# Starting the first block on what it reads, ending the last block without a next one, and new orders for the preparation

**Profiler page.** How to read it: one execution, slowest core, us unless ns; L and a number is a source line. 1 busy time by engine, 2 the same in 40 slices (tenths; PEclk the granted TensorE clock), 3 DMA queues, 4 the chain that set the end, 5 groups by cost and what they waited for, 6 DMA issues and landing times.

```text
span 1847.5 us, 37420 instructions
## 1 busy us (share of the span) xinstructions
PE 1793.8 (97%) x13746; PEld 1241.9 (67%) x13746; DVE 1391.4 (75%) x2859; ACT 1223.8 (66%) x2582; POOL 306.4 (17%) x270
## 2 busy tenths in 40 slices
PE   4878999999999999999999999999999999999998
PEld 2336767676766768676766758677666757676675
DVE  6987867869586877868586877958676776858686
ACT  7967848576574848666584847666584857657483
POOL 0000212203030212203021221203021220303021
PEclk9999999999999999999999999999999999999999
DMA  8111223121312222131312322131322213121222
GB/s 326 69 69 47 58 58 81 32 81 39 81 47 61 78 47 76 41 79 41 89 47 58 81 44 76 36 78 47 85 53 58 81 34 74 43 81 47 64 75 58
DMA packets 217581, 125.74 MB, mean 68 GB/s; under 512 B 179662, under 2 KB 180790, under 8 KB 216886
## 3 DMA queue, kind: packets, MB, share of 16 engines
q1 hardware_dynamic: 216870, 122.30, 25.0%
q10 hardware_dynamic: 528, 1.05, 0.2%
HBM read 72.18 MB, written 8.65 MB: 44 GB/s over the span
## 4 chain that ended last, share of the span: by engine, by line
PE 90%; DVE 5%; DMA 1%; ACT 1%; issue 1%; SPq 1%; DVEq 1%; ACTq 0%
PE bank L910 88%; DMA big<-in_L_ffn_W_down_dram 1%; DVE wug L624 1%; DVE wi L666 1%; PE bank L728 1%; PE bank L729 0%; DVE big L509 0%; ACT big L460 0%; DVE wo L675 0%; SPq L873 0%; PE bank L717 0%; DVE wd L509 0%; DVE big L510 0%; ACT wi L464 0%; PE bank L732 0%
## 5 line engine op out<-in xcount | busy, mean ns | idle before, releaser
L910 PE MATMUL bank<-pair,wug 128*128 128x256 f16 x6144 | 699.8, 273 | 0.0
L910 PEld LDWEIGHTS bank<-pair,wug 128*128 128x128 f16 x6144 | 596.3, 98 | 90.3 <-issue 3.4
L910 PE MATMUL bank<-wd,h 128*128 128x512 f16 x1536 | 360.3, 379 | 0.0
L1183 POOL TENSOR_TENSOR state<-state,dec 128x512 f32<-128x512 f32 x64 | 84.2, 1325 | 1066.2 <-ACT neg L1098 805.4
L910 PEld LDWEIGHTS bank<-wd,h 128*128 128x128 f16 x1536 | 149.1, 98 | 160.5 <-DVE h L1241 0.2
L1230 DVE SCALAR_TENSOR_TENSOR pair<-pair,conv 128x256 f32<-128x256 f32 x384 | 193.2, 548 | 78.8 <-ACT pair L1046 68.9
L910 PE MATMUL bank<-wi,pair 128*128 128x512 f16 (+1 forms) x1152 | 201.6, 330 | 3.1 <-DVEq L1343 3.1
L910 PE MATMUL bank<-pair,wi 128*128 128x256 f16 x1536 | 172.9, 273 | 0.0
L1112 ACT ACTIVATE Mx<-Mx,cs_own 128x128 f32<-128x128 f32 x512 | 162.2, 388 | 8.2 <-DMA Mx<-cs_rows 7.6
L910 PEld LDWEIGHTS bank<-wi,pair 128*128 128x128 f16 x1152 | 101.5, 99 | 98.0 <-issue 3.9
L910 PEld LDWEIGHTS bank<-pair,wi 128*128 128x128 f16 x1536 | 149.9, 98 | 16.9
(11 more groups left out here) (253 smaller groups left out, 2715.9 us busy)
## 6 DMA issues: line engine op xcount, KB each, us to landing
Mx<-cs_rows SPq DMA_DIRECT2D x128, 256.0 KB, 3.7
pair<-in_L_attn_u_dram SPq DMA_DIRECT2D x17, 512.0 KB, 3.6
Mx<-in_L_attn_u_dram SPq DMA_DIRECT2D x16, 512.0 KB, 3.8
out_dram<-Mx SPq DMA_DIRECT2D x16, 512.0 KB, 2.8
big<-in_L_ffn_W_down_dram SPq DMA_DIRECT2D x2, 2048.0 KB, 18.1
wug<-in_L_attn_in_proj_w_dram SPq DMA_DIRECT2D x2, 2048.0 KB, 13.4
pair<-in_L_ffn_W_gate_dram SPq DMA_DIRECT2D x4, 1024.0 KB, 5.3
pair<-in_L_ffn_W_up_dram SPq DMA_DIRECT2D x3, 1024.0 KB, 16.9
```

What stands on the lines that cost most here:

```text
L910: ins = nc.tensor.matmul(out, lhsT, rhs, start=first and n == 0, stop=last and n == len(pairs) - 1)
L1183: pool.tensor_tensor(half, half, bcast(dec3[:, 2, c, 8 * hf:8 * hf + 8], HD), ALU.mult).then_inc(state_faded, 1)
```

**Timings so far.**

| what | before |
|---|---|
| time, median of three runs | 1848.21 us |
| the profiled execution | 1849.32 us, span 1847.5 us |
| TensorE (PE) busy | 1793.8 us, 97% |
| VectorE (DVE) busy | 1391.4 us, 75% |
| ScalarE (ACT) busy | 1223.8 us, 66% |
| part of the chain that ended last in TensorE's products of the blocks (L910) | 88% |
| first product of the first block starts | 162.34 us |
| last transpose of the first x issued; median from issue to landing | 157.65 us; 2.5 us |
| TensorE's last product ends | 1842.21 us |
| residual load of the last block issued | 1839.00 us |

**Reference program.**

```python
def reference(...):
    xn = layernorm(x)
    return x + attn(xn) + ffn(xn)

def attn(u):                                   # heads 16 x 64, state 64
    z, x, B, C, dt = split(u @ in_proj_w)      # 1024, 1024, 64, 64, 16
    x = silu(causal_conv1d(x, conv_weight, conv_bias))      # 4 taps
    k, q = elu(B) + 1, elu(C) + 1
    dt = softplus(dt + dt_bias); a = exp(-dt * exp(A_log))
    y = ssd_chunked(q, k, x, a) + D_param * x  # decayed attention and a running state
    y = y * rsqrt(mean(y * y) + 1e-6) * norm_scale * silu(z)
    return y @ out_proj_w

def ffn(x):                                    # 512 -> 2048 -> 512
    x = fwht(x * SU_ug) / 64
    x = silu(x @ W_gate.T * s_gate) * (x @ W_up.T * s_up)
    x = fwht(x * SU_dp) / 64
    return x @ W_down.T * s_down
```

**Change tried.** Preparation: the second group of the up projection (nat1) is loaded before the first half of the down projection (dn0), and the orders of TensorE, ScalarE and VectorE are new lists of the same steps, but for ScalarE's step pk, which was only a wait and now stands at its readers. First block: TensorE waits for the split input projection, for the last copy of the preparation and for the transposed x, no longer for all five engines to report the preparation done; banks that the preparation used last, and the first two feed-forward products, wait for the last store of it, and the output product waits for wo. Last block: no next x is loaded, normalized, split or transposed; in every block the final sum waits for the down products only at the half that they close; and the last output is stored in two halves of 256 KB, each after its sum.

```diff
@@ PREP_PE @@
...
-T12 nb4 T13 nb5 T14 H12 H13 T15 T16 fs4 T17 H14 H15 T18 T19 H16 H17 T20 H18 H19 T21 fs5 H20 H21 T22 T23 T24
-H22 fs6 H23 T25 T26 H24 T27 H25 fs7 T28 H26 H27 T29 pk H28 T30 H29 T31 H30 H31 T32 T33 H32 T34 H33 T35 H34 T36
...
+nb4 H11 T14 fs3 nb5 T15 H12 H13 T16 H14 fs4 H15 T17 H16 T18 H17 T19 T20 H18 H19 fs5 T21 T22 H20 H21 T23 H22
+T24 T25 H23 T26 fs6 H24 H25 fs7 T27 T28 H26 H27 T29 T30 H28 pk H29 T31 H30 T32 H31 T33 H32 T34 H33 T35 H34 T36
...
@@ PREP_ACT @@
-sq0 nq0 dsc0 T0 T1 dsc1 sq1 T2 H0 dsc2 T3 H1 dsc3 dsq0 dsq1 T4 T5 H2 dsq2 dsq3 H3 H4 T6 T7 sq2 nq1 T8 T9 H5 H6
-nq2 nq3 H7 T10 T11 sq3 H8 nq4 H9 nq5 H10 T12 T13 sq4 H11 H12 T14 T15 wi0 wi1 H13 T16 T17 H14 H15 wi2 wi3 T18
...
+T0 sq0 T1 nq0 sq1 H0 T2 H1 T3 dsc0 dsc1 dsq0 dsc2 dsc3 T4 T5 dsq1 dsq2 H2 dsq3 H3 T6 H4 T7 H5 sq2 nq1 T8 T9 H6
+nq2 sq3 T10 nq3 H7 T11 nq4 H8 nq5 H9 H10 T12 T13 H11 sq4 wi0 T14 T15 H12 H13 wi1 T16 H14 T17 wi2 H15 wi3 T18
...
@@ PREP_DVE @@
 PREP_DVE = """
-bb0 bb1 fs0 db00 H0 bb2 fs1 H1 nb0 db01 bb3 H2 db10 H3 H4 db11 fs2 nb1 H5 bb4 H6 nb2 H7 db20 nb3 fs3 H8 nb4 H9
-H10 nb5 ws H11 bb5 H12 fs4 wi0 wi1 H13 H14 H15 wi2 wi3 db21 H16 H17 H18 H19 bb6 fs5 bb7 H20 db30 H21 fs6 H22
-H23 H24 H25 fs7 pk H26 H27 db31 wo0 wo1 H28 H29 H30 wo2 H31 wo3 wo4 wo5 wo6 wo7 H32 H33 H34 H35 H36 lna H37
-lnb lnc H38 H39 xl0 xl1 H40 H41 H42 H43 H44 H45 H46 H47
+bb0 bb1 fs0 H0 H1 fs1 bb2 db00 db01 nb0 bb3 H2 db10 H3 H4 db11 H5 H6 nb1 db20 nb2 bb4 fs2 nb3 H7 db21 nb4 H8
+H9 nb5 ws H10 fs3 H11 wi0 fs4 H12 H13 wi1 H14 bb5 wi2 H15 wi3 fs5 H16 H17 bb6 H18 H19 H20 db30 bb7 H21 fs6 H22
+H23 db31 H24 fs7 H25 H26 pk H27 wo0 H28 wo1 H29 wo2 H30 wo3 wo4 H31 H32 wo5 wo6 wo7 H33 H34 H35 H36 H37 lna
+lnb lnc H38 xl0 H39 H40 H41 xl1 H42 H43 H44 H45 H46 H47
 """.split()
 PREP_SP = """
-wo1 dn0 nat1 dn2 nat2 nat3 in nat4 nat5 nat6 nat7 wo2
+wo1 nat1 dn0 nat2 dn2 nat3 in nat4 nat5 nat6 nat7 wo2
 """.split()
 
 
@@ -445,6 +445,7 @@
                             dst, sc = wug[:, a, 0, g * 512:(g + 1) * 512], su_scale[:, g, a:a + 1]
                         else:
                             a = n - UG_UNITS
+                            act.wait_ge(all_scales, 1)
                             dst, sc = wd[:, a, 0, :], down_store[:, a:a + 1]
                         nc.scalar.activation(dst, banks[2 + n % 4][:, :], ACT.Copy, scale=sc).then_inc(hw_high, 1)
                     elif k == "wi":
@@ -463,9 +464,8 @@
 
                         nc.scalar.activation(wi_flat[:, (KD - 1) * 2 * DPROJ:(KD - 1) * 2 * DPROJ + FF].bitcast(BF16), down_nat[:, n, :], ACT.Square,
                                              scale=float(FF) ** 0.5, accum_out=nsq[:, 32 + n:33 + n]).then_inc(down_squared, 1)
-                    elif k == "pk":
+                    elif k == "wo":
                         act.wait_ge(all_scales, 1)
-                    elif k == "wo":
                         act.wait_ge(wo_loaded, 16)
                         act.wait_ge(mixed_used, 2 * GR)
                         nc.scalar.activation(wo[:, n, 0, :], wo_nat[:, n, :], ACT.Copy, scale=wo_store[:, n:n + 1]).then_inc(wo_high, 1)
@@ -818,6 +818,10 @@
         def number(at):
             return at[0] if len(at) == 1 else 10 * at[0] + at[1]
 
+        def down_closes(j):
+
+            return PE_STEPS.index(f"D{KF - 1}") > PE_STEPS.index(f"O{j}")
+
         def position(step):
             return ring[RING.index(step) % BANKS]
 
@@ -828,9 +832,11 @@
         def _(sp):
             sp.wait_ge(prepared, 5)
 
-            def body(i, following, first=False):
+            def body(i, first=False, last=False):
                 for s in SP_STEPS:
                     k, at = kind(s), index(s)
+                    if last and k in ("xin", "xd"):
+                        continue
                     if k == "store":
                         if not first:
                             sp.wait_ge(out_ready, i * NT)
@@ -851,7 +857,7 @@
                         sp.wait_ge(v_turned[2], (i + 1) * 2 * 16)
                         sp.sem_inc(turns, 1)
                         sp.wait_ge(v_turned[3], (i + 1) * 2 * 16)
-                        sp.dma_start(xin[:, :, :], x_v[following]).then_inc(x_loaded, 16)
+                        sp.dma_start(xin[:, :, :], x_v[i + 1]).then_inc(x_loaded, 16)
                     elif k == "res":
                         sp.wait_ge(ring_filled, (i + 1) * NR + filled("itr11"))
                         sp.dma_start(res[:, :, :], x_v[i]).then_inc(res_loaded, 16)
@@ -880,29 +886,29 @@
 
             sp.sem_inc(out_stored, 16)
             for i in range(NBLOCKS):
-                body(i, (i + 1) % NBLOCKS, first=i == 0)
-            sp.wait_ge(out_ready, NBLOCKS * NT)
-            sp.dma_start(out_v[NBLOCKS - 1], res[:, :, :]).then_inc(out_stored, 16)
-            sp.wait_ge(x_loaded, 16 * (NBLOCKS + 1))
-            sp.wait_ge(out_stored, 16 * (NBLOCKS + 1))
-            sp.wait_ge(xT_loaded, 4 * 16 * (NBLOCKS + 1))
+                body(i, first=i == 0, last=i == NBLOCKS - 1)
+            for j in range(NT):
+                sp.wait_ge(out_ready, (NBLOCKS - 1) * NT + j + 1)
+                sp.dma_start(out_v[NBLOCKS - 1][:, j, :], res[:, j, :]).then_inc(out_stored, 16)
+            sp.wait_ge(out_stored, 16 * (NBLOCKS + 2))
 
         @block.tensor
         def _(pe):
             for s, k in ((ug_filled, KF), (h_used, KF)):
                 pe.sem_inc(s, k)
-            pe.wait_ge(prepared, 5)
+            pe.wait_ge(wi_split, 1)
+            pe.wait_ge(wt_copied, UNITS)
 
             def bank(i, s):
 
                 prior, ago = before(s)
+                if ago > i:
+                    if RING.index(s) % BANKS >= 2:
+                        pe.wait_ge(hw_stored, UNITS)
+                    return position(s)
                 reader, count = (act_emptied, NR_ACT) if RING_READER[kind(prior)] == "act" else (dve_emptied, NR_DVE)
                 pe.wait_ge(reader, (i + 1 - ago) * count + emptied(prior))
                 return position(s)
-
-            def down_closes(j):
-
-                return PE_STEPS.index(f"D{KF - 1}") > PE_STEPS.index(f"O{j}")
 
             def products(out, pairs, first=True, last=True):
 
@@ -933,7 +939,10 @@
                         ins.then_inc(ring_filled, 1)
                     elif k == "F":
                         c = number(at)
-                        pe.wait_ge(h_whole, (i + 1) * KF + c - 1)
+                        if i == 0 and c < 2:
+                            pe.wait_ge(hw_stored, UNITS)
+                        else:
+                            pe.wait_ge(h_whole, (i + 1) * KF + c - 1)
                         for n, col in enumerate((FF + c * P, c * P)):
                             ins = products(ug[c % 2][:, n * TB:(n + 1) * TB],
                                            [pq for a in range(KD) for pq in three(lambda u: wug[:, a, u, col:col + P], lambda u: xnT[:, a, u, :])])
@@ -1001,6 +1010,7 @@
                     elif k == "O":
                         c = at[0]
                         pe.wait_ge(yT_loaded[c], (i + 1) * 4 * 16)
+                        pe.wait_ge(wo_split, CX)
                         products(acc[c][:, :], [pq for a in range(CX) for pq in three(lambda u: yT[c][:, a, u, :], lambda u: wo[:, a, u, :])],
                                  first=False, last=not down_closes(c)).then_inc(acc_filled, 1)
 
@@ -1141,7 +1151,7 @@
                         if c == 1 and hf == 1:
                             act.wait_ge(yT_loaded[0], (i + 1) * 4 * 16)
                         nc.scalar.activation(by_tile(y_hi[c][hf]), y[c][hf], ACT.Copy).then_inc(y_high, 1)
-                    elif k == "xh":
+                    elif k == "xh" and i < NBLOCKS - 1:
                         act.wait_ge(dve_emptied, (i + 1) * NR_DVE + emptied("itr11"))
                         high_xn(act, i, at[0])
 
@@ -1318,13 +1328,13 @@
                             dve.wait_ge(yT_loaded[0], (i + 1) * 4 * 16)
                         dve.wait_ge(y_high, (i + 1) * 4 + 2 * c + hf + 1)
                         nc.vector.tensor_tensor(by_tile(y_lo[c][hf]), y[c][hf], by_tile(y_hi[c][hf]), ALU.subtract).then_inc(y_split, 1)
-                    elif k == "xl":
+                    elif k == "xl" and i < NBLOCKS - 1:
                         low_xn(dve, i, at[0])
-                    elif k == "lna":
+                    elif k == "lna" and i < NBLOCKS - 1:
                         norm_sums(dve, i)
-                    elif k == "lnb":
+                    elif k == "lnb" and i < NBLOCKS - 1:
                         norm_root(dve)
-                    elif k == "lnc":
+                    elif k == "lnc" and i < NBLOCKS - 1:
                         norm_apply()
                     elif k == "fin":
                         if not first:
@@ -1332,8 +1342,9 @@
 
             def final_sum(i):
                 dve.wait_ge(res_loaded, i * 16)
-                dve.wait_ge(h_used, (i + 1) * KF)
                 for j in range(NT):
+                    if down_closes(j):
```

(21 more changed lines are left out.)

**Outcome.** The edit hardly moved the run time (-0.25%).

The changed kernel takes 1844.87 us (median of 12 runs, 1842.01 to 1846.52) against 1849.05 us (12 runs of the kernel before beside it, 1847.84 to 1850.84): a ratio of 0.9975, with a 95% interval of 0.9967 to 0.9982. That is 4.2 us less, where 7.8 had been forecast, and 0.7 us above the range.

The account below looks back on a forecast made before the run. TensorE was taken to bound the sixteen blocks and VectorE the preparation. Gains of 4 + 1 + 1.3 + 1.5 = 7.8 us off 1848.2 gave 1840.4 us, range 1836.0 to 1844.2.

Parts of the forecast that it names:

- early load, 4 us, and 1 us for stalls that the new orders close: Preparation: second up-projection group near 17 instead of 22.28 us, VectorE keeping 4 us; new orders may save 1 us more.
- The 1 us for stalls: Preparation: short stalls that the new engine orders may close, counted as 1 us.
- Handover: Preparation to first block: without awaiting all engines, the first block starts about 161 instead of 162.34 us, saving 1.3 us.
- End: Last block: residual there before TensorE ends, first half stored early, so the end is near 1846 instead of 1847.5, saving 1.5.
- the norm work taken from the last block: Last block: the removed norm work was claimed to be off TensorE's path; no gain was counted for it.
- The way to a slower kernel that the forecast named: Preparation: down butterflies behind a late-loaded third mixing step make VectorE wait, adding some 12 us, then 1852; slower 0.03.

**Why the prediction was wrong.**

The forecast was 1840.4 us with a range of 1836.0 to 1844.2; the measured time is 1844.87. The direction was right, the size wrong: the largest of the four terms and the 1 us beside it brought nothing, and the two others came out 2.5 us larger than forecast. That the miss is no greater is owed to these two, and so in part luck.

**Main cause of the measured gain: the first block's start and the last block's end.** With the four old preparation lists and all the rest of the change the kernel took 1844.67 us beside 1849.98 for the kernel before (ratio 0.9974, interval 0.9964 to 0.9984); the whole change has 0.9975. Of these 5.3 us the last block's part alone brought 2.0 (1848.00 us) and the first block's waits 3.3. With one of these waits put back, that of the first use of each bank for VectorE's count, the kernel took 1848.22 us.

**The step that failed: "early load, 4 us, and 1 us for stalls that the new orders close".** The forecast had the second up-projection group 5 us sooner, and VectorE did get it 5.24 us sooner (17.04 against 22.28 us). It then let VectorE keep most of that lead because ScalarE is only half busy from 97 us on. But the lead was gone long before: VectorE's fourth mixing step, with the same steps ahead of it in both lists, starts at 40.40 us, against 40.51 before. Between the two places VectorE has no wait of 0.3 us or more in the kernel before; in the changed kernel it has five, of 2.48 and 0.31 us for ScalarE's high parts, 0.57 for TensorE, 0.57 for ScalarE's scaling and 0.92 for TensorE, 4.85 in all. Three things share the stretch from 14 to 35 us. ScalarE works with hardly a gap from 14.34 (its squares now stand ahead of its scaling, which starts at 24.58 instead of 19.68). The loads keep the DMA engines full at its start (share 1.01 to 1.04 between 14 and 26 us in either order): moving one 1 MB group ahead of 2 MB delayed ScalarE's start on the latter by 2.4 us (21.71 with the new load order alone, 19.27 with the old one). And in the kernel with the squares cut the second down load lands at 29.8, which held ScalarE up as soon as the latter had less to do. With the load order changed alone the kernel took 1847.06 us, 2.4 more than with the old one; with the engine lists changed alone 1845.86; with 3 us of ScalarE's squares left out of the changed kernel 1846.46.

The 1 us for stalls didn't come either: from the fourth mixing to the last store, the kernels with the new lists took 120.6 to 124.9 us, those with the old ones 119.2 to 121.0. A wait of 13.47 us on one engine was read as time to be had, where it was only the place at which a shared stretch showed. Idle time 60 us further on didn't repay it: a difference of 1.05 us at the fourth mixing between two profiles of the new lists was still 1.04 at 151 us. The forecast also took what VectorE leaves idle between 20 and 60 us in the kernel before for mostly drains; 2.28 of those 4.01 us are the end of that same wait.

The Trainium skill has a rule on the loads, in DMA: Bandwidth & Descriptors, section Issuing engines are not separate DMA queues: transfers started from different engines share the same 16 DMA engines and interleave. In the changed kernel the mean share of the 16 engines is 1.03 in the windows of 20 to 30 and 30 to 40 us, at 404 and 408 GB/s, so there an order of loads only chooses who waits. SyncE issues nearly all of them, so no run here shows what a second issuing engine would do.

**What came with the new lists instead is scatter.** From the fourth mixing to the last store, six profiles with the old engine lists took 119.2 to 121.0 us. Four with the new ones took 120.6, 122.3, 122.6 and 124.9 us (the last with the squares left out). Two profiles with the same new lists, the changed kernel and the one with the wait for five reports, are equal to 0.1 us until 35 us, with a pause of TensorE of 3.70 and 3.69 us just before; then one has a granted clock of 0.69 and the other 0.83 between 30 and 40 us, two Hadamard products take 1.92 us (35.79) against 1.10 (35.41), and the fourth mixing starts at 40.40 against 39.35. That 1.05 us is still there in VectorE's store at 151 us (151.13 against 150.09), and another 1.7 us joins it behind that (last store 162.67 against 159.94), where the granted clock of 150 to 160 us is 0.83 against 1.00. The times spread accordingly: from lowest to highest 4.5 to 6.4 us for the four kernels with the new engine lists (4.5 for the changed kernel), 0.9 to 3.0 us for the six with the old ones. The mean granted clock of the twelve runs of the changed kernel points the same way: 0.994 to 0.997 in the eight up to 1845.20 us, 0.992 and 0.993 in the four above. That the clock is the cause of the spread, and not the other way round, is argued from the one pair of profiles and not shown; why the old lists lose less wasn't tried.

**Handover, forecast 1.3 us: right place, the dear wait not named and the clock left out; 3.3 between the medians.** The forecast put the first product's start down to the wait for all engines and saw 1.57 us between the last store (160.77) and the first product (162.34). It missed two things. First, which wait: with the wait for the five reports alone put back, beside the old lists, the kernel took 1843.61 us, so its cost doesn't show in the time (0.7 us in the trace); with the first use of the banks waiting again for VectorE's count, it took 1848.22, 3.6 more than with neither. That count is given behind VectorE's own wait for the reports and a drain, so TensorE starts 1.57 us after the last store, and 0.18 behind the reports alone. Second, the clock. After 3.08 us of idleness TensorE had a granted clock of 0.66 between 162 and 166 us, that is, part of the time the lower of its levels (1.2 of 2.4 GHz), and its first 96 products took 11.0 us; after 1.70 us of idleness the clock stayed at 1.00, and they took 9.5. So 1.5 us of the gain is clock, and about 1.7 the earlier start (160.90 with the old lists against 162.61 with the last block's part alone). In the kernel before, the first 24 products show the clock: 3.02 us against 1.66. The Trainium skill says in TensorE: Matmul & The Clock Gate, section HAM oscillation — how this bites in real kernels, that TensorE falls back to its lower clock in a long enough wait between groups of matmuls, and starts the next group on it; these two traces agree, one pause on each side.

**End, forecast 1.5 us: right mechanism, measured 2.0.** The forecast had the residual in time, and half a sum and half a store at the end. With the last block's part alone TensorE ends at 1842.60 (before 1842.21), and the span ends 3.2 us behind it instead of 5.3. The half store takes 2.0 us from issue to landing, where 2.4 had been estimated from 2.8 for the whole. The forecast's own parts already gave more than its 1.5: 1842.21, 0.7 to sum and 2.4 to store make 1845.3, 2.2 us under 1847.5, and not 1846. That the norm work taken from the last block is off TensorE's path was right.

**Sum.** Forecast 5 + 1.3 + 1.5; measured about 0 + 3.3 + 2.0 = 5.3 with the old lists. With the new ones the medians give 4.2; the difference of 1.1 us lies within the intervals of the two ratios. The profiled executions add up with no rest, since from the first product on kq (behind the first 96 products) to TensorE's last one each takes 1669.1 to 1669.2 us:

| kernel | last store ends | from there to the first product on kq | TensorE's end to the span's end | span |
|---|---|---|---|---|
| before | 160.77 | 12.3 | 5.3 | 1847.5 |
| last block's part alone | 161.04 | 12.4 | 3.2 | 1845.8 |
| changed, old lists, banks' counts awaited | 160.00 | 12.4 | 3.3 | 1844.9 |
| changed, old lists, five reports awaited | 159.95 | 9.5 | 3.3 | 1841.9 |
| changed, old lists | 161.46 | 8.8 | 3.3 | 1842.7 |
| changed, only the load order new | 162.71 | 8.8 | 3.2 | 1843.9 |
| changed | 162.67 | 7.9 | 3.3 | 1843.0 |
| changed, only the engine lists new | 165.56 | 7.9 | 3.3 | 1845.9 |

So the changed kernel is 1.9 us later at its last store, gains 4.4 in the handover and 2.0 at the end, 4.5 us of span in all. Of the 4.4, 0.9 comes with the new engine lists, with which TensorE starts the first block before the last store ends; that pays back half of the 1.9.

The way to a slower kernel that the forecast named, mixing the third group on VectorE ahead of the down butterflies (the additions and subtractions that mix the down weights) while its load is late, didn't come: that step starts at 26.87 us without a wait. What cost time was the down load behind the early group, 2.4 us with the load order changed alone.

**What to carry to other kernels.**

A long wait on the busiest engine isn't a gain in hand: follow what it would do next, and who else uses that stretch, up to the first place where both traces meet again. At a handover list every semaphore that the next phase's first instruction waits for, also the ones that are "given at the start" by another engine, and see behind what they are given. Price a pause of TensorE with the clock that follows it, and where the runs of a kernel spread more than before, compare several runs and not one profile.

**What the runs showed of the hardware.**

- A pause of 3.08 us of TensorE was followed by a clock of 0.66 between 162 and 166 us; pauses of 2.29 and 1.70 us, at the same point of the program, by 1.00. The difference is 1.5 us in the first 96 products.
- The same pause didn't always cost the same: after 3.70 and 3.69 us at 35 us, in two kernels alike up to there, the granted clock of 30 to 40 us was 0.69 and 0.83.
- An extra hop over VectorE (a wait for reports, a drain, a semaphore) put TensorE's start 1.57 us behind the last store instead of 0.18 with the wait for the reports alone.
- Moving a load of 1 MB ahead of one of 2 MB gave the first 5.2 us and took 2.4 from the engine that works on the second, at a DMA share of 1.03 between 14 and 26 us.
- Splitting the last output of 512 KB into two halves shortened its landing from 2.8 to 2.0 us only; the rest of the 2 us at the end came from a residual that was there in time (0.55), and from half a sum (0.66).
